# Attention of a graph network on one core: logits and messages read from PSUM by VectorE, five columns transposed ahead, sums beside the next running maxima

### What does this kernel compute?

```python
w_m = (efeat @ W_msg + b_msg).reshape(E, in_f, -1)
w_a = (efeat @ W_attn + b_attn).reshape(E, in_f, -1)
h_src = feat[src][:, :, None]
e1 = w_m * h_src
e2 = w_a * h_src
seg_max = jax.ops.segment_max(e2, dst, num_segments=N)
ex = jnp.exp(e2 - seg_max[dst])
denom = jax.ops.segment_sum(ex, dst, num_segments=N)
attn = ex / denom[dst]
ft = jax.ops.segment_sum(e1 * attn, dst, num_segments=N)
return ft.sum(axis=1)
```

### What was edited?

Logits and messages are no longer copied out of PSUM. The products are written with all 256 logits of a column ahead of its 256 messages, and VectorE reads both there: the running maxima and the differences read the logits, the weighting reads the messages. The copies by ScalarE and mbuf are gone. A column's PSUM bank is therefore held until its messages are weighted, which VectorE now does first in a step, in two pieces (columns 0 and 1, then 2 to 6); TensorE waits for each piece ahead of the next group's products. zT holds seven columns instead of two, and TensorE transposes five columns of the next group after the products of this one. The running sums now stand beside the running maxima of the same column number, and the segment maxima come after them; the differences are taken in four pieces and the exponential in two.

```diff
...
-HG = 4
+EARLY = 5
+SPLIT = 2
...
-        zT = sb("zT", [P, 2, 3 * P])
+        zT = sb("zT", [P, G, 3 * P])
...
-        mbuf = wide_buf[:, (G + 1) * 2 * DD:].rearrange("p (a g c) -> p a g c", a=2, c=DD)
...
+        logits, msgs = ps[:, 0:G, 0:DD], ps[:, 0:G, DD:2 * DD]
...
-                    sp.wait_ge(a_d[s], j + 1)
+                    sp.wait_ge(a_d[s], 2 * j + 2)
...
-            def copy_out(s, which, dest, lo, hi):
...
+            def turned(j, s, k):
+                act.wait_ge(a_tr[s], j * G + k + 1)
+                nc.scalar.activation(zT[0:CW, k, :], ps[0:CW, G, 0:3 * P], ACT.Copy).then_inc(a_trs[s], 1)
+
+            def weights(j, s, piece):
+                lo, hi = ((SPLIT, G), (0, SPLIT))[piece]
+                act.wait_ge(a_d[s], 2 * j + piece + 1)
+                last = nc.scalar.activation(bbuf[:, lo:hi, 0, :], dbuf[:, s, lo:hi, :], ACT.Exp)
+                if piece:
+                    last = nc.scalar.activation(bbuf[:, G, 0, :], dbuf[:, s, G, :], ACT.Exp)
+                last.then_inc(a_exp[s], 1)
+
+            def group(j, s):
+                b, jb = 1 - s, j - 1 + s
+                for k in range(EARLY - 1):
+                    turned(j, s, k)
+                weights(jb, b, 0)
+                turned(j, s, EARLY - 1)
+                weights(jb, b, 1)
+                for k in range(EARLY, G):
+                    turned(j, s, k)
+
...
             def turn(j, s, k):
-
+                if k:
+                    pe.wait_ge(a_trs[s], j * G + k)
                 for c in range(3):
                     last = nc.tensor.transpose(ps[0:CW, G, c * P:(c + 1) * P], z[:, s, k, FROM[c] * F:FROM[c] * F + CW], idm[:])
                 last.then_inc(a_tr[s], 1)
 
-            def group(j, s, old):
+            def first_turns(j, s):
                 pe.wait_ge(a_z[s], j + 1)
-                if old:
-                    pe.wait_ge(a_trs[1 - s], (j + s) * G)
-                turn(j, s, 0)
+                for k in range(EARLY):
+                    turn(j, s, k)
+
+            def group(j, s, first, more):
+                b, jb = 1 - s, j - 1 + s
                 for k in range(G):
+                    if not first and k in (0, SPLIT):
+                        pe.wait_ge(a_w[b], 2 * jb + (1 if k == 0 else 2))
                     pe.wait_ge(a_trs[s], j * G + k + 1)
-                    if k + 1 < G:
-                        turn(j, s, k + 1)
-                    if old and k in (0, HG):
-                        pe.wait_ge(a_out[1 - s], (j + s) * 2 - (1 if k == 0 else 0))
                     for c in range(3):
-                        w = (NEW[c + 1] - NEW[c]) * 2 * D
-                        last = nc.tensor.matmul(ps[:, k, NEW[c] * 2 * D:NEW[c] * 2 * D + w],
-                                                zT[0:CW, (s * G + k) % 2, c * P:(c + 1) * P], wsb[0:CW, c, 0:w], start=True, stop=True)
-                    if k in (HG - 1, G - 1):
-                        last.then_inc(a_mm[s], 1)
+                        n = NEW[c + 1] - NEW[c]
+                        last = nc.tensor.matmul(ps[:, k, :].rearrange("p (t i o) -> p i t o", t=2, o=D)[:, NEW[c]:NEW[c + 1]],
+                                                zT[0:CW, k, c * P:(c + 1) * P],
+                                                wsb[0:CW, c, 0:n * 2 * D].rearrange("p (i t o) -> p i t o", t=2, o=D),
+                                                start=True, stop=True)
+                    last.then_inc(a_mm[s], 1)
+                    if EARLY + k < G:
+                        turn(j, s, EARLY + k)
+                if more:
+                    first_turns(j + s, b)
 
...
                 def running_max(j, s, k):
-                    if k == 0:
-                        dve.wait_ge(a_out[s], j * 2 + 1)
-                    if k == HG:
-                        dve.wait_ge(a_out[s], j * 2 + 2)
+                    dve.wait_ge(a_mm[s], j * G + k + 1)
                     return mark(v.scalar_tensor_tensor(amax[:, s, k, :], amax[:, 1 - s, G - 1, :] if k == 0 else amax[:, s, k - 1, :],
-                                                       aring[:, s, 0, k:k + 1], dbuf[:, s, k, :], ALU.add, ALU.max))
+                                                       aring[:, s, 0, k:k + 1], logits[:, k, :], ALU.add, ALU.max))
 
                 def segment_max(s, k):
...
+                def differences(s, lo, hi):
+                    top = amax[:, s, lo:hi, :] if lo == G - 1 else smax[:, lo:hi, :]
+                    return tt(dbuf[:, s, lo:hi, :], logits[:, lo:hi, :], top, ALU.subtract)
+
+                def last_maxima(j, s, last, m):
+                    need(m)
+                    m = segment_max(s, G - 2)
+                    differences(s, G - 1, G)
+                    need(m)
+                    m = segment_max(s, G - 3)
+                    if not last:
+                        ring_copy(j + s, 1 - s)
+                    need(m)
+                    m = segment_max(s, G - 4)
+                    differences(s, G - 3, G - 1)
+                    need(m)
+                    m = segment_max(s, G - 5)
+                    need(m)
+                    m = segment_max(s, G - 6)
+                    differences(s, SPLIT, G - 3).then_inc(a_d[s], 1)
+                    need(m)
+                    dve.wait_ge(a_top, 16 * (2 * j + s))
+                    need(segment_max(s, 0))
+                    differences(s, 0, SPLIT)
                     v.scalar_tensor_tensor(dbuf[:, s, G, :], amax[:, 1 - s, G - 1, :], aring[:, s, 0, 0:1], smax[:, 0, :],
                                            ALU.add, ALU.subtract).then_inc(a_d[s], 1)
 
                 def weighted(j, s):
-                    dve.wait_ge(a_exp[s], j + 1)
-                    tt(bbuf[:, 0:G, 1, :], mbuf[:, s], bbuf[:, 0:G, 0, :], ALU.mult).then_inc(a_w[s], 1)
+                    dve.wait_ge(a_exp[s], 2 * j + 2)
+                    for lo, hi in ((0, SPLIT), (SPLIT, G)):
+                        tt(bbuf[:, lo:hi, 1, :], msgs[:, lo:hi, :], bbuf[:, lo:hi, 0, :], ALU.mult).then_inc(a_w[s], 1)
+                    dve.wait_ge(a_w[s], 2 * j + 2)
 
...
+                def step(j, s, last, ahead, put_before):
 
                     b, jb = 1 - s, j - 1 + s
                     if ahead:
                         outer(jb + 1, b)
+                    weighted(jb, b)
+                    t = rescaled(b)
+                    if put_before:
+                        dve.wait_ge(a_put[b], 32 * jb)
+                    need(t)
+                    t = mark(running_sum(b, 0))
                     m = running_max(j, s, 0)
+                    for k in range(1, G):
+                        need(t)
+                        if k < G - 1:
+                            t = mark(running_sum(b, k))
+                        else:
+                            running_sum(b, k).then_inc(a_st[b], 1)
                         need(m)
+                        m = running_max(j, s, k)
+                    last_maxima(j, s, last, m)
                     dve.wait_ge(a_st[b], jb + 1)
 
...
```

More of the change, by code:

```diff
@@ L273, in gnn_program @@
         a_mm = ring("a_mm")
-        a_out = ring("a_out")
         a_d = ring("a_d")
@@ L636, in _ @@
+            for k in range(G):
+                turned(0, 0, k)
+            group(0, 1)
+            with act.Fori(1, AHALF) as j:
                 for s in range(2):
[L637 to L640, removed]
+                    group(j, s)
+            for piece in range(2):
+                weights(AHALF - 1, 1, piece)
             asked(ab[:], ab[:], ACT.Exp)
@@ L758, in _ @@
+                    last.then_inc(a_mm[s], 1)
[3 more added lines that the diff above has]
+                    first_turns(j + s, b)
             pe.wait_ge(s_feat, 1)
-            group(0, 0, False)
-            group(0, 1, True)
-            with pe.Fori(1, AHALF) as j:
+            first_turns(0, 0)
+            group(0, 0, True, True)
+            group(0, 1, False, True)
+            with pe.Fori(1, AHALF - 1) as j:
                 for s in range(2):
-                    group(j, s, True)
+                    group(j, s, False, True)
@@ L764, in _ @@
+            group(AHALF - 1, 0, False, True)
+            group(AHALF - 1, 1, False, False)
             carry(1, [st[:, 1, G - 1, c * P:(c + 1) * P] for c in range(4)] + [amax[:, 1, G - 1, c * P:(c + 1) * P] for c in range(2)])
@@ L1113, in running_sum @@
                                                   bbuf[:, k, :, :].rearrange("p t c -> p (t c)"), ALU.mult, ALU.add)
-                def maxima_turn(j, s, i):
-                    return running_max(j, s, i) if i < G else segment_max(s, 2 * G - 2 - i)
-                def step(j, s, last, ahead, jb_put):
+                def step(j, s, last, ahead, put_before):
                     b, jb = 1 - s, j - 1 + s
@@ L1124, in step @@
                         outer(jb + 1, b)
-                    m = running_max(j, s, 0)
[L1126 to L1130, removed]
-                        need(m)
```

(13 more changed lines are left out.)

### What did one profiled run look like?

The page is one execution under the profiler, slowest core; times in us unless marked ns, Lnnn a source line. Parts: engine busy times, 40 slices in busy tenths (PEclk is TensorE's granted clock), DMA queues, the critical chain, the costliest instruction groups (busy, mean ns, idle before and its releaser), DMA issues.

```text
span 8966.5 us, 198172 instructions
## 1 busy us (share of the span) xinstructions
PE 6117.7 (68%) x80111; PEld 5880.0 (66%) x80111; DVE 7156.1 (80%) x13409; ACT 2045.3 (23%) x2824; POOL 7003.7 (78%) x5079
## 2 busy tenths in 40 slices
PE   5888836666666666666666660788858888488884
PEld 5888835555555555555555550788858888488884
DVE  7999959999999999999999995777747777477674
ACT  0000024444444444444444442000000000000000
POOL 5777768888888888888888885677776777677775
PEclk9999967777777777777777775899979999799997
DMA  3333323333333333333333332222212222122221
GB/s 85 87 86 86 85 53 110 116 110 110 111 116 110 111 111 116 111 111 111 116 111 110 111 116 86 46 45 47 46 28 47 46 45 46 24 50 46 45 46 23
DMA packets 794205, 721.33 MB, mean 80 GB/s; under 512 B 216528, under 2 KB 753936, under 8 KB 794096
## 3 DMA queue, kind: packets, MB, share of 16 engines
q1 hardware_dynamic: 619088, 619.16, 21.8%
q0 software_dynamic: 170064, 98.99, 7.8%
q10 hardware_dynamic: 5008, 2.59, 0.1%
HBM read 225.81 MB, written 497.71 MB: 81 GB/s over the span
## 4 chain that ended last, share of the span: by engine, by line
POOL 54%; issue 26%; DVE 12%; PE 4%; DMA 3%; ACT 1%; SPq 0%; POOLq 0%; DVEq 0%; ACTq 0%
POOL hsrc L429 29%; POOL msg L429 21%; PE ps L698 3%; DVE run L1000 3%; POOL got L429 2%; DVE msg L978 1%; DVE wide_buf L963 1%; DVE st L963 1%; DMA sidx<-src_sorted 1%; DMA msg<-feat,sidx 1%; DVE dbuf L809 1%; DVE junk L1009 1%; DVE junk L1007 1%; POOL wide_buf L429 1%; POOL st L429 0%
## 5 line engine op out<-in xcount | busy, mean ns | idle before, releaser
L429 POOL DMA_INDIRECT hsrc<-feat,aidx x1568 | 3599.8, 2296 | 565.8 <-issue 544.8
L429 POOL DMA_INDIRECT msg<-feat,sidx x2352 | 2269.4, 965 | 835.9 <-issue 731.7
L737 PE MATMUL ps<-idm,z 128*102 128x128 f32 x4704 | 1055.2, 346 | 1625.3 <-DVE z L809 1425.2
L698 PE MATMUL ps<-parts,wide_buf 128*128 128x112 bf16 x32928 | 1709.7, 217 | 515.6 <-DVE wide_buf L963 515.6
L698 PEld LDWEIGHTS ps<-parts,wide_buf 128*128 128x128 bf16 x32928 | 1692.5, 100 | 533.4 <-issue 432.7
L753 PE MATMUL ps<-wsb,zT 102*128 102x192 f32 (+1 forms) x9408 | 1972.6, 357 | 0.0
L698 PE MATMUL ps<-parts,st 128*128 128x112 bf16 x32928 | 1748.7, 219 | 316.1 <-DVE st L963 316.1
L698 PEld LDWEIGHTS ps<-parts,st 128*128 128x128 bf16 x32928 | 1731.4, 102 | 332.5 <-DVE st L963 332.4
L753 PEld LDWEIGHTS ps<-wsb,zT 102*128 102x128 f32 x9408 | 1861.7, 229 | 18.5
L737 PEld LDWEIGHTS ps<-idm,z 128*102 128x102 f32 x4704 | 669.0, 162 | 1804.3 <-issue 1466.7
L614 ACT ACTIVATE zT<-ps 102x384 f32<-102x384 f32 x1568 | 770.0, 491 | 1710.5 <-PE ps L737 1710.5
(11 more groups left out here) (212 smaller groups left out, 4253.2 us busy)
## 6 DMA issues: line engine op xcount, KB each, us to landing
state_tab<-st SPq DMA_DIRECT2D x448, 896.0 KB, 5.3
dbuf<-quot_tab SPq DMA_DIRECT2D x224, 448.0 KB
run_tab<-run SPq DMA_DIRECT2D x224, 224.0 KB
msg<-feat,sidx POOLq DMA_INDIRECT x2352
top_tab<-smax SPq DMA_DIRECT2D x224, 128.0 KB
hsrc<-feat,aidx POOLq DMA_INDIRECT x1568, 3.4
efs<-in_ef SPq DMA_DIRECT2D x224, 59.5 KB, 1.9
msg<-in_x,sidx POOLq DMA_INDIRECT x784
```

Source lines behind the costliest of these rows:

```text
L429: return pool.indirect_dma_start(dest, None, table, rows_at(idx))
L698: last = nc.tensor.matmul(ps[:, 4 * s + t // PB, (t % PB) * QW:(t % PB + 1) * QW].rearrange("p (q c) -> p q c", c=D), hot[s][:, m, t * P:( ...
L737: last = nc.tensor.transpose(ps[0:CW, G, c * P:(c + 1) * P], z[:, s, k, FROM[c] * F:FROM[c] * F + CW], idm[:])
```

### What were the times without the change?

| | before |
|---|---|
| time, median of 3 runs | 8968.61 us (8965.98 to 8969.59) |
| time of the profiled execution | 8968.31 us |
| its span | 8966.5 us |
| VectorE (DVE) busy | 7156.1 us, 80% |
| GpSimd (POOL) busy | 7003.7 us, 78% |
| TensorE (PE) busy | 6117.7 us, 68% |
| ScalarE (ACT) busy | 2045.3 us, 23% |
| 2000 to 5000 us, inside the attention: DVE, POOL, PE, ACT busy | 2745.3, 2605.4, 1887.3, 1377.1 us |
| the same stretch: mean granted clock of TensorE | 0.77 |

### Faster or slower?

About level: a run takes 0.23% more time than it did.

| | before | after |
|---|---|---|
| time, median | 8967.51 us (41 runs) | 8986.01 us (41 runs) |
| ratio to before, 95% interval | | 1.0023 [1.0018, 1.0028] |
| time and span of the profiled execution | 8968.31, 8966.5 us | 8986.51, 8984.7 us |
| 2000 to 5000 us: DVE, POOL, PE, ACT busy | 2745.3, 2605.4, 1887.3, 1377.1 us | 2820.4, 1213.3, 1891.5, 866.9 us |
| the same stretch, mean granted clock of TensorE | 0.77 | 0.77 |

The account below looks back on a forecast made before the run. VectorE and GpSimd holding each other up were taken to bound a group at 18.63 us. VectorE's 18.0 us plus 0.2 us waiting for TensorE gave 18.2 us; 224 x (18.63 - 18.2) = 96 us less: 8875 us, range 8760 to 9080.

Parts of the forecast that it names:

- VectorE's wait for the gathers ahead of z: In each attention group VectorE waits 1.44 us for GpSimd's gathers ahead of z; expected to vanish.
- GpSimd was to be freed: Seven maxima, the weighting and the differences lose one SBUF operand, so GpSimd's gathers find more openings; 1.44 us wait goes.
- VectorE's own work: VectorE's issue per attention group: 17.19 us, plus 0.47 for extra pieces and 0.35 for unhidden segment maxima and weighting stop: 18.0.
- three extra pieces: Added VectorE instructions from splitting its work, about 0.155 us each by two differences, 0.47 us a group.
- Transposing ahead shortens TensorE's idle time, so I count 0.2 us of it: At TensorE's group start: of 1.2 us possible VectorE waiting for slow products, only 0.2 us was counted.
- Slow columns: TensorE starts each group slow: second maximum waits 0.8 us, third 0.4; group 19.2 us, 9097 us. Any slowdown over 0.2%: chance 0.30.
- Fast columns: TensorE's product columns at 1.04 us instead of 1.92 us after idleness: VectorE's maxima wait for nothing.

### Why was the prediction wrong?

The changed kernel is 0.23% slower (ratio 1.0023 [1.0018, 1.0028]), 8986.0 against 8967.5 us, where 8875 us was forecast. **The main cause is that VectorE now waits 0.88 us in each of the 224 groups for TensorE's products, which start only once the messages of the group before have been weighted, and start at half clock.** With fourteen identity transposes a group that keep TensorE at work ahead of the products, and nothing else altered, that wait fell to 11.4/169 = 0.07 us a group and the kernel took 8774.9 us, 2.1% less than before. With the running maxima moved two columns later the wait for products fell to 0.13 us and the kernel took 8923.6 us.

- **VectorE's wait for the gathers ahead of z, 1.44 us a group, was to go: right.** Its 232.4 us in 161 groups became nothing in 160.
- **GpSimd was to be freed because maxima, weighting and differences lose one SBUF operand: a mechanism that works, but not the one needed here.** In the kernel before, with the running maxima reading a constant from PSUM and their order kept, the mean gather fell from 2317 to 1546 ns and the time to 8636.9 us. Yet the changed kernel keeps its short gathers (1155 ns) with the maxima read from SBUF, and the kernel before keeps its long ones (2316 ns) when another SBUF tile is read. So something else that changed was enough. The new order of VectorE's work is the likeliest, and it was not tried alone. That the wait went as forecast is in part luck.
- **VectorE's own work was put at 18.0 us a group: up to 0.3 us too high.** Group time less idle time ahead of the maxima is 18.75 - 0.88 = 17.87 us, against 18.63 - 1.44 = 17.19 us before. But with the added transposes a group without any wait lasts 17.68 us, so part of the 17.87 belongs to the waits. Busy time rose from 2745.3/161 = 17.05 to 2820.4/160 = 17.63 us. Of that, the differences are 3 x 686 + 415 - 1758 - 422 = 293 ns, and the weighting is 683 + 1481 - 2019 = 145 ns, together 0.44 us where three extra pieces had been put at 0.47.
- **"Transposing ahead shortens TensorE's idle time, so I count 0.2 us of it": the step that failed.** TensorE's wait at the start of a group did shrink, from 974.0/161 = 6.0 us (for z) to 736.6/160 = 4.6 us (for the weighting), but products still began at half clock, 2.07 us for a first column, and the granted clock of the stretch from 2000 to 5000 us stayed 0.77. VectorE stood idle 0.88 us a group for them, and by the groups without a wait the loss is 1.09 us. Slow columns had been priced at 0.8 + 0.4 us of waiting, and 0.59 + 0.87 us was measured, a group of 19.2 us against 19.36; it was wrong to give them a small share, as every second group was such a slow one, with two waits. Fast columns had been priced at no wait at all; in the other groups the second column still took 1.64 us and one wait of 0.26 us stood, in a group of 18.22 us on average.

The balance a group: - 1.44 (wait for gathers) + 0.68 (own work) + 0.88 (wait for products) = + 0.12 us, times 224 is 27 us; 18.5 us was measured, within what one group more or less in 3000 us makes.

The Trainium skill, "TensorE: Matmul & The Clock Gate", section "HAM oscillation — how this bites in real kernels", describes a loop in which the wait for data drops the clock each time, so that every tile starts cold. The trace agrees: TensorE stood idle for 4.6 us in each group, here for VectorE's weighting, and its first column then took 2.07 us against 1.04 us at full clock.

The Trainium skill, "SBUF — State Buffer", section "Who interferes with whom", says that a VectorE instruction with two SBUF inputs contends with a GpSimd instruction that reads SBUF, and one with at most one, outside VectorE's two-port modes, does not. With the maxima of the kernel before read from PSUM the trace agrees (2317 to 1546 ns). The Trainium skill, "SBUF — State Buffer", section "SBUF: two separate sides", has the shared ports locked for one whole instruction. Gathers of 1.42 and 1.15 us in the changed kernel, with the maxima read from SBUF, fit that: they ended 0.82 and 0.81 us behind the one instruction beside which each began. The gather of 6.78 us in the kernel before, beside a row of instructions of 0.48 and 0.75 us of the same kinds, does not; the measurement decides.

### What carries over to other kernels?

When a resource is held longer, such as a PSUM bank until its last reader, ask which engine must now start from rest at a fixed point of the loop and price its first instructions at the clock that it has after the idle stretch, not at its best. An idle engine may have time for work that only brings its clock up: here 2366 added instructions in 3000 us made the changed kernel 211 us faster. And look for the smallest part of a change that brings the gain: one operand of the running maxima read from PSUM, in the kernel before, was worth 329 us, where the changed kernel gained 191 us on the kernel before even with its waits almost gone (8965.7 to 8774.9 us). The run with that operand leaves out the logits of the maxima, though, and a bank would have to be found for them.

### What was not expected of the hardware?

- A software gather of 0.94 us took 6.78 us while VectorE ran scalar_tensor_tensor instructions back to back, and ended 0.82 us after the end of the first tensor_tensor behind them, in the kernel before. With the running maxima of that kernel read from PSUM it was one gather of 3.40 us. In the changed kernel with the maxima read from SBUF the same kinds of instruction, with the same 0.39 and 0.66 us between starts, let gathers through in at most 2.2 us. Why is open.
- Fourteen transposes a group whose results nobody reads made the changed kernel 2.3% faster (8986.0 to 8774.9 us).
- The changed kernel's groups fell into alternating lengths, 19.36 and 18.24 us, with no difference in their work: the clock rose at another point of each. In the slow one the columns at half clock were the first two (2.07 and 1.92 us), in the fast one the second already had part of the full clock (1.64 us). The kernel before alternated too, mostly between 17.17 and 19.69 us, but there every longer group held some 2.4 us of waiting for a gather.
